# Placing v by transfers, q produced transposed, halves interleaved, and a token mix read from PSUM

## The diff under test

- v: the matmul with a spreading matrix and the masked copy that made vbd are replaced by 16 small DMA transfers per step into a zeroed vbd; three more transfers make chunk-masked copies of v, so that the state growth is one matmul of 272 columns per half instead of four of 68.
- q: the product is computed transposed, [feature, token], in 64-row halves of PSUM, one matmul per group, contraction half and sequence half; the transposes of q and the copy after them go.
- State growth, scores and the state's part of the attention's output alternate between the two sequence halves. PSUM is laid out anew, with two pairs of banks, and the pairs of VectorE operations for the two halves become one.
- Token mix: ScalarE scales the PSUM tile by 1 - mu twice (for xk and xr), one token shifted, and VectorE adds mu times the PSUM tile. The hT tile and the difference tile go.
- The order and the lags of the stages change on all engines.

```diff
+            def place_v(k, q):
+                for n in range(NC):
+                    for j in range(J):
+                        sp_eng.dma_start(vbd[j * C:(j + 1) * C, q, :, n, j, 0:HD],
+                                         vaug[n * C:(n + 1) * C, q, :, NC - 1, j, 0:HD], ...
+                                         ).then_inc(v_placed[q], 16)
+            def mask_v(k, q):
+                sp_eng.wait_ge(A["vaug"], upto(k))
...
+                for n in range(NC - 1):
+                    sp_eng.dma_start(vaug[0:(n + 1) * C, q, :, n], vaug[0:(n + 1) * C, q, :, NC - 1], ...
+                                     ).then_inc(v_masked[q], 16)
...
-                transposes(psT, f1.h, f1.s["hTp"])
+                bank_free(f2.s["xk"], k - 4)
+                bank_free(f2.s["xr"], k - 4)
+                transposes(psT1, f1.h, f1.s["hTp"])
...
             def attn_T(k, q):
                 pe.wait_ge(A["h"], upto(k))
-                bank_free(f2.s["hT"], k - 2)
+                bank_free(f1.s["xk"], k + 1)
+                bank_free(f1.s["xr"], k + 1)
...
-                for p in range(2):
-                    last = products(psKVQ[p], lambda ci: h2T[:, ci, p, :], lambda ci: wkvq[:, ci, :])
+                for p in range(2):
+                    last = products(psKV[:, p, :], lambda ci: h2T[:, ci, p, :], lambda ci: wkvq[:, ci, 0:2 * KV])
...
+            def q_product(k, q):
...
                 for g in range(G):
-                    last = tr(psQ[:, g, :], qt[:, g].rearrange("q p n -> q (p n)"), ident[:])
+                    for ci in range(CI):
+                        for p in range(2):
+                            last = mm(psQ[p * KV:(p + 1) * KV, g, :], wkvq[:, ci, (2 + g) * KV:(3 + g) * KV],
+                                      h2T[:, ci, p, :], start=ci == 0, stop=ci == CI - 1, skip_group_check=True)
...
-            def v_spread(k, q):
...
             def state_growth(k, q):
+                pe.wait_ge(v_masked[q], 16 * (NC - 1) * (k // 2 + 1))
...
-                for n in range(NC):
-                    for p in range(2):
-                        last = mm(psS[p * KV:(p + 1) * KV, n, :], kf[0:(n + 1) * C, p, :],
-                                  vaug[0:(n + 1) * C, q, p].rearrange("q j d -> q (j d)"),
+                for p in range(2):
+                    last = mm(psS[p * KV:(p + 1) * KV, :], kf[:, p, :], vaug[:, q, p].rearrange("q n j d -> q (n j d)"),
                                   start=True, stop=True)
...
+            def scores(k, q):
...
                 for n in range(NC):
+                    for p in range(2):
+                        last = mm(psA[:, p, n], kbd[p * KV:(p + 1) * KV, n].rearrange("q j s -> q (j s)"),
+                                  qf[p * KV:(p + 1) * KV, q, :, n * C:(n + 1) * C], start=True, stop=True)
...
+            def attend(k, q):
...
                 for g in range(G):
                     for n in range(NC):
+                        for p in range(2):
+                            last = mm(psO[n * C:(n + 1) * C, p, g * J:(g + 1) * J].rearrange("q j d -> q (j d)"),
+                                      qf[p * KV:(p + 1) * KV, q, g, n * C:(n + 1) * C],
+                                      st[p * KV:(p + 1) * KV, q, n, :], start=False, stop=g == G - 1,
+                                      skip_group_check=True, tile_position=(p * KV, n * C))
...
             def body(stage):
+                stage(ffn_V, 5, f2, f1, 3)
+                stage(output_product, 3)
+                stage(ffn_T2, 4)
+                stage(q_product, 2)
+                stage(ffn_R, 1, f1, f2, -4)
+                stage(state_growth, 2)
+                stage(ffn_V, 1, f1, f2, -4)
+                stage(k_transpose, 2)
+                stage(ffn_K, 4, f2, f1, 3)
                 stage(ffn_T1, 0)
...
+                stage(scores, 2)
+                stage(ffn_R, 4, f2, f1, 3)
+                stage(attend, 2)
                 stage(attn_T, 1)
                 stage(ffn_K, 0, f1, f2, -4)
                 stage(output_transpose, 2)
...
+                stage(kv_product, 1)
...
-                activation(f.hT[:, :, :, 1:], psT, ACT.Copy).then_inc(f.s["hT"], 1)
+                columns = f.w[:].rearrange("q i c p t -> q (i c p) t")
+                activation(columns[:, :, 0], f.carry[:, n], ACT.Copy)
+                for i, omu in enumerate((omuk, omur)):
+                    for ci in range(CI):
+                        last = activation(f.w[:, i, ci, :, 1:], ps[:, ci], ACT.Identity, scale=omu[:, ci:ci + 1])
+                last.then_inc(f.s["w"], 1)
+                act.wait_ge(f.s["w"], upto(k))
+                activation(f.carry[:, n + 1], columns[:, :, P], ACT.Copy).then_inc(f.s["carry"], 1)
...
                 for ci in range(CI):
-                    last = v.scalar_tensor_tensor(out=f.mixed[name][:, q, ci], in0=f.d[:, ci], scalar=mu[:, ci:ci + 1],
-                                                  in1=f.hT[:, ci, :, 0:P], op0=ALU.mult, op1=ALU.add)
+                    last = v.scalar_tensor_tensor(out=f.mixed[name][:, q, ci], in0=ps[:, ci], scalar=mu[:, ci:ci + 1],
+                                                  in1=f.w[:, i, ci, :, 0:P], op0=ALU.mult, op1=ALU.add)
```

More of the change, by code:

```diff
@@ L100, in ffn_buffers @@
             f.s = {s: sem(f"{n}_{s}_done") for s in
-                   ("stats", "mv", "veps", "rstd", "nmr", "h", "hTp", "hT", "edge", "d", "xk", "xr",
+                   ("stats", "mv", "veps", "rstd", "nmr", "h", "hTp", "w", "carry", "xk", "xr",
                     "kp", "relu", "ka", "rp", "th", "vp",
@@ L119, in macaron_program @@
         kf = sb("kf", P, 2, KV)
-        vaug = sb("vaug", P, 2, 2, J, V1)
+        vaug = sb("vaug", P, 2, 2, NC, J, V1)
         kbd = sb("kbd", P, NC, J, C)
-        yq, eq, qt = (sb(n, P, G, 2, KV) for n in ("yq", "eq", "qt"))
-        qf = sb("qf", P, 2, NC, G, C)
+        yq, eq = sb("yq", P, G, P), sb("eq", P, G, P)
+        qf = sb("qf", P, 2, G, P)
         vbd = sb("vbd", P, 2, 2, NC, J, V1)
@@ L135, in macaron_program, with psum @@
         z = sb("z", P, 2, D)
[L137 to L143, removed]
+        def psum(name, banks=1):
+            return ctx.enter_context(nc.psum_tensor(name, [P, banks * 512], F32))
@@ L144, in macaron_program, with by_half @@
+        bank_T, bank_K, bank_R, bank_V = (psum(n) for n in ("bank_T", "bank_K", "bank_R", "bank_V"))
+        bank_A, bank_B = psum("bank_A", 2), psum("bank_B", 2)
+        bank_A0, bank_A1, bank_B0, bank_B1 = (b[:, n * 512:(n + 1) * 512] for b in (bank_A, bank_B) for n in range(2))
+        def by_half(bank):
+            return bank.rearrange("q (c p t) -> q c p t", c=CI, p=2)
         psR = bank_R[:, :].rearrange("q (p d) -> q p d", p=2)
         psV = bank_V[:, :].rearrange("q (p d) -> q p d", p=2)
-        psQ = bank_Q[:, :].rearrange("q (g t) -> q g t", g=G)
@@ L147, in macaron_program @@
[L147 to L153, removed]
@@ L154, in macaron_program @@
-        psW = bank_1[:, :].rearrange("q (p d) -> q p d", p=2)
+        psK = bank_K[:, :].rearrange("q (c n) -> q c n", c=CI)
+        psT1, psT2, psTA = by_half(bank_T[:, :]), by_half(bank_T[:, :]), by_half(bank_T[:, :])
+        psQ = bank_B0.rearrange("q (g t) -> q g t", g=G)
+        psKV = bank_B1[:, 0:4 * KV].rearrange("q (p n) -> q p n", p=2)
+        psKT = bank_B1[:, 0:P]
+        psS = bank_B1[:, 0:NC * VW]
+        psO = bank_B[:, :].rearrange("q (p n) -> q p n", p=2)[:, :, 0:G * VW].rearrange("q p (h d) -> q p h d", d=V1)
@@ L156, in macaron_program @@
+        psA = bank_A[:, :].rearrange("q (p c n) -> q p c n", p=2, c=NC)
+        psOT = by_half(bank_A1)
+        psW = bank_A1.rearrange("q (p d) -> q p d", p=2)
         ffn_loaded, kv_loaded, w_loaded = sem("ffn_loaded"), sem("kv_loaded"), sem("w_loaded")
@@ L186, in macaron_program @@
         loads.append((wq_raw[:], Wq.rearrange("(o q) c -> q o c", q=P)))
-        for dst, src in ((bq_rep, bq), (bo_rep, bo), (beta_rep, beta), (gamma_rep, gamma)):
+        for dst, src in ((bo_rep, bo), (beta_rep, beta), (gamma_rep, gamma)):
             loads.append((dst[:], row(src).broadcast_to([P, D])))
+        for p in range(2):
+            for j in range(J):
+                q0 = p * KV + j * HD
+                loads.append((bqT[q0:q0 + HD], bq.rearrange("(j g f) -> j f g", j=J, g=G)[j]))
         for gp in range(2):
@@ L257, in store @@
                 sp_eng.dma_start(out_dram[k // NT, k % NT], x3[:, q]).then_inc(stored[q], 16)
+            def mask_v(k, q):
+                sp_eng.wait_ge(A["vaug"], upto(k))
+                if isinstance(k, int) and k == 0:
+                    sp_eng.wait_ge(consts, 3)
+                for n in range(NC - 1):
+                    sp_eng.dma_start(vaug[0:(n + 1) * C, q, :, n], vaug[0:(n + 1) * C, q, :, NC - 1],
+                                     allow_slow_non_contiguous=True).then_inc(v_masked[q], 16)
+            def place_v(k, q):
+                for n in range(NC):
+                    for j in range(J):
```

(233 more changed lines are left out.)

123 lines of the change are left out of this document (45 added, 78 removed), and 3 rows, old and new, of the table A.

## The program it belongs to

```
def ffn(x):
    x_prev = concatenate([zeros(B, 1, C), x[:, :-1]], axis=1)
    xr = mu_r * x + (1 - mu_r) * x_prev
    xk = mu_k * x + (1 - mu_k) * x_prev
    return sigmoid(xr @ W_r.T) * (square(relu(xk @ W_k.T)) @ W_v.T)

def attn(x):                                   # 16 heads of 16, 4 heads of k and v
    q, k, v = x @ Wq + bq, (x @ Wk + bk) @ Wc @ We, (x @ Wv + bv) @ Wc @ We
    qf, kf = elu(q) + 1, elu(k) + 1            # k and v repeated 4 times over the heads
    num = einsum("bhsf,bhsfd->bhsd", qf, cumsum(einsum("bhsf,bhsd->bhsfd", kf, v), axis=2))
    den = einsum("bhsf,bhsf->bhs", qf, cumsum(kf, axis=2)) + 1e-6
    return layernorm(x + (num / den) @ Wo + bo) * gamma + beta

x = x + 0.5 * ffn(layernorm(x))
x = x + attn(layernorm(x))
x = x + 0.5 * ffn(layernorm(x))
```

## Where the time went without the edit

| | |
|---|---|
| time, median of 3 | 787.8 us (787.26 to 788.05) |
| the profiled execution's own time | 789.75 us |
| its span | 788.0 us |
| granted TensorE clock, mean | 0.991 |
| busy: TensorE matmul | 758.0 us (96%) |
| busy: TensorE weight load | 633.2 us (80%) |
| busy: VectorE | 652.4 us (83%) |
| busy: ScalarE | 365.7 us (46%) |
| busy: GpSimd | 389.9 us (49%) |
| chain that ended last, on TensorE | 93% |
| between two starts of the second block's bank_K product (400.70 and 423.86 us) | 23.16 us |

### One profiled run, no edit

The page is one execution under the profiler, slowest core; times in us unless marked ns, Lnnn a source line. Parts: engine busy times, 40 slices in busy tenths (PEclk is TensorE's granted clock), DMA queues, the critical chain, the costliest instruction groups (busy, mean ns, idle before and its releaser), DMA issues.

```text
span 788.0 us, 22463 instructions
## 1 busy us (share of the span) xinstructions
PE 758.0 (96%) x8127; PEld 633.2 (80%) x8127; DVE 652.4 (83%) x1934; ACT 365.7 (46%) x737; POOL 389.9 (49%) x703
## 2 busy tenths in 40 slices
PE   5699999999999999999999999999999999999994
PEld 4477888888888888888888888888888888888773
DVE  4379878899888889888888988888898888898772
ACT  2244445454454544445545454454544545444332
POOL 4245555545545454555645455555455465544431
PEclk9899999999999999999999999999999999999998
DMA  5000000000000000000000000000000000000000
GB/s 155 13 16 15 15 15 27 30 28 27 23 3 27 27 27 27 27 13 13 27 27 27 27 27 6 20 27 27 27 27 27 0 27 27 13 13 13 15 15 27
DMA packets 20889, 19.12 MB, mean 24 GB/s; under 512 B 2688, under 2 KB 20864, under 8 KB 20864
## 3 DMA queue, kind: packets, MB, share of 16 engines
q1 hardware_dynamic: 20864, 18.78, 7.6%
HBM read 10.39 MB, written 8.39 MB: 24 GB/s over the span
## 4 chain that ended last, share of the span: by engine, by line
PE 93%; DVE 3%; POOL 1%; issue 1%; ACT 1%; DMA 0%; SPq 0%; POOLq 0%; DVEq 0%; ACTq 0%
PE bank_K L312 15%; PE bank_R L312 14%; PE bank_V L312 14%; PE bank L312 7%; PE bank L432 6%; PE bank_T L323 6%; PE bank_KV L312 5%; PE bank_Q L312 5%; PE bank_KV L418 4%; PE bank L408 4%; PE bank_KV L445 2%; PE bank_Q L445 2%; PE bank_KV L450 2%; PE bank_Q L450 2%; PE bank L323 2%; PE bank_Q L394 2%
## 5 line engine op out<-in xcount | busy, mean ns | idle before, releaser
L312 PE MATMUL bank_K<-f_xk,wkT 128*128 128x256 f32 x512 | 126.5, 392 | 4.3 <-DVE f_xk L692 4.3
L312 PE MATMUL bank_R<-wrT,f_xr 128*128 128x256 f32 x512 | 123.2, 384 | 0.0
L312 PE MATMUL bank_V<-wvT,f_ka 128*128 128x256 f32 x512 | 121.3, 380 | 0.0
L935 POOL TENSOR_TENSOR x<-x,f_t 128x512 f32<-128x512 f32 x32 | 44.0, 1376 | 144.9 <-DVE f_t L704 144.9
L312 PEld LDWEIGHTS bank_K<-f_xk,wkT 128*128 128x128 f32 x512 | 97.9, 197 | 17.7 <-DVE f_xk L692 5.0
L312 PEld LDWEIGHTS bank_R<-wrT,f_xr 128*128 128x128 f32 x512 | 96.8, 194 | 15.1
L312 PEld LDWEIGHTS bank_V<-wvT,f_ka 128*128 128x128 f32 x512 | 94.9, 190 | 11.9
L692 DVE SCALAR_TENSOR_TENSOR f_xk<-f_d,muk,f_hT 128x256 f32<-128x256 f32 x128 | 85.1, 706 | 3.4
L692 DVE SCALAR_TENSOR_TENSOR f_xr<-f_d,mur,f_hT 128x256 f32<-128x256 f32 x128 | 84.8, 720 | 0.0
L522 ACT ACTIVATE f_hT<-bank_T 128x512 f32<-128x512 f32 x64 | 38.2, 597 | 85.7 <-PE bank_T L323 85.7
L941 POOL TENSOR_TENSOR h2b<-h,bo_rep 128x512 f32<-128x512 f32 x32 | 43.8, 1369 | 41.2 <-ACT h L502 41.2
(11 more groups left out here) (131 smaller groups left out, 1617.1 us busy)
## 6 DMA issues: line engine op xcount, KB each, us to landing
x_in<-in_L_attn_x_dram SPq DMA_DIRECT2D x32, 256.0 KB, 2.7
out_dram<-x SPq DMA_DIRECT2D x32, 256.0 KB, 2.2
wk_raw<-in_L_ffn_W_k_dram SPq DMA_DIRECT2D x1, 256.0 KB, 3.0
wr_raw<-in_L_ffn_W_r_dram SPq DMA_DIRECT2D x1, 256.0 KB, 3.9
wv_raw<-in_L_ffn_W_v_dram SPq DMA_DIRECT2D x1, 256.0 KB, 3.9
wq_raw<-in_L_attn_Wq_dram SPq DMA_DIRECT2D x1, 256.0 KB, 3.1
wo_p<-in_L_attn_Wo_dram SPq DMA_DIRECT2D x8, 32.0 KB, 3.8
bq_rep<-in_L_attn_bq_dram SPq DMA_DIRECT2D x1, 128.0 KB, 3.3
```

The costliest lines, as they stand in the source:

```text
L312: last = mm(out_of, lhs_of(ci), rhs_of(ci), start=ci == 0, stop=ci == CI - 1)
L935: g_.tensor_tensor(x3[:, q], x2[:, q], f2.t1[:], ALU.add).then_inc(f2.s["y"], 1)
```

## On the chip

The edit saved 6.0% of the run time.

| | before | after |
|---|---|---|
| time, median | 787.92 us (787.26 to 793.08, 4 runs) | 741.14 us (737.96 to 742.99, 4 runs) |
| ratio to before, 95% interval | | 0.9398 [0.9363, 0.9432] |
| span of the profiled execution | 788.0 us | 741.2 us |
| busy: TensorE / VectorE / ScalarE / GpSimd | 758.0 / 652.4 / 365.7 / 389.9 us | 697.4 / 497.7 / 426.5 / 362.1 us |
| one step in the steady state | 23.16 us | 21.14 us |

The account below looks back on a forecast made before the run. TensorE was taken to set the pace, with VectorE and ScalarE slack. Terms gave -1.6 us per step, perfect halves about -2.8; with 0.3 stall allowed, -1.9 between the overlaps times 32 is -60: 728 us, range 692 to 800.

Parts of the forecast that it names:

- two halves of the array would run side by side: TensorE's half-column matmuls: with overlap the step shrinks, by 1.6 us at 1.5 times the speed, about 2.8 if perfect.
- The TensorE terms: Step's TensorE time: -1.42 - 2.9 + 0.95 + 2.6 - 0.31 - 0.55 = -1.6 us.
- State growth: TensorE, each step: halves going 1.5 times as fast take 0.61 us instead of 0.92.
- scores: TensorE, each step: halves going 1.5 times as fast take 1.09 us instead of 1.64.
- The q product: TensorE, each step: q columns, 1.95 us in the old form, produced transposed on half columns, 2.6 us with overlap.
- its price without overlap: Transposed q product on TensorE: twice the streaming, 3.9 us, if two halves do not overlap.
- The stall on the transposes' bank: Shared PSUM bank: transposed h stays some 5 us before the next transposes may write; 0.3 us stall per step allowed.
- -1.9 us times 32 is -60: Whole kernel: a saving between the two overlap cases, -1.9 us per step, over all 32 steps.
- The counter-case: TensorE halves do not overlap: +0.5 us and 0.3 us bank stall per step, about 813 us; slower was given 0.18.

## Afterwards

### Why the prediction was right, and where it was off

- **The outcome and its cause.** Forecast were 728 us, with 692 to 800 as range, because two halves of the array would run side by side; measured were 741.14. The cause is shown: with the same matmuls run half after half the kernel took 800.36 us, slower than the 787.92 of before, and its step 23.21 us instead of 21.14. Without the alternation no gain is left. Taking the q transposes and the spreading of v off TensorE (1.42 us per step) only pays for the transposed q product, which takes 3.25 us when its halves follow one another and 1.90 when they alternate. What the new order of the stages is worth by itself was not run.
- **The TensorE terms.** State growth was forecast at 0.61 us and scores at 1.09, since halves were expected to go 1.5 times as fast when they overlap; measured 0.61 and 1.10. The q product was put at 2.6 and took 1.90. Of these 0.7 us, 0.43 come from its price without overlap, forecast as 3.9 and measured as 3.25; in part because the forecast had added the durations of the old product's two halves (2.9 us), which overlap, where their starts give 2.59. The rest is that its halves went 1.7 times as fast and not 1.5.
- **The attention's output.** It was counted as unchanged and lost 0.55 us (2.44 to 1.89). The alternation of its state part is only 0.15 of them: run half after half, this part took 0.96 us instead of 0.81, and the whole output 2.04. The other 0.40 stay without alternation. What remains is that the masked products and the state products now form two groups, where before they formed four in turn, so that TensorE changes less often between 128-row and 64-row matmuls; no run isolated this.
- **What was missed against it.** Full-array products directly behind matmuls on part of the array take longer: 1.92, 1.92 and 1.83 us instead of 1.73, in all 0.48 us per step. Putting the q product and the state growth next to each other, so that one stretch on half columns per step goes, cut the step by 0.34 us and the time to 730.42 us: bank_V lost its 0.10 us, bank_R 0.09, the two groups themselves 0.15. So for the two products beside these groups the cause is shown to be their neighbours; for the third, behind the scores, it is argued. The Trainium skill, "TensorEngine Tiling (Array Packing)", under "Key Properties", says that a change of tiling mode drains the engine, and that tiles run independently. Both agree with these traces, 0.34 us per step for one stretch less, and 1.90 against 3.25 us for the q product; no row shows the drain itself.
- **The stall on the transposes' bank.** 0.3 us per step were allowed for the bank that now stays taken through eight operations. No such stall recurs in the steady state: the mix operations that read PSUM take 472 ns, not the 700 assumed. The kernel with the old mix, which frees the bank after one copy, has the same step of 21.12 us and took 744.20 us.
- **Where the 13 us went.** The weak place of the forecast is its product, "-1.9 us times 32 is -60". The saving per step was near, -2.02 measured, though partly by luck: the two changes that the forecast left out, -0.55 and +0.48 us, nearly cancel. But only 27 steps run at that pace: from the third step's output product (92.05 us before, 96.77 after) to the thirtieth's (717.37 and 667.68). They bring 625.3 - 570.9 = 54.4 us. The head grew by 4.7 and the tail by 2.9 us (73.5 instead of 70.6), which leaves 46.8.
- **Why the head grew.** The transfers of v were left out of the sum. In the first three steps their chain of 10 to 11 us isn't hidden, and TensorE waits 9.8 us in all ahead of the product that needs them. With the transfers left out the head is 11.7 us shorter, the tail 2.5, and the kernel takes 729.56 us, close to the 728 of the forecast, which had no term for them.
- **The counter-case.** If halves did not overlap, the forecast was 813 us; the run without alternation, which keeps the cheaper state growth, gave 800.36. Its argument was that the state growth before alternated between halves without gain, 57 ns per instruction. That was a poor guide: there the number of rows changed with every chunk of 32 tokens. In one matmul of 272 columns per half the same work takes 0.61 instead of 0.92 us. Whether it was the changing rows that kept it from overlapping was not isolated.

### What to carry to other kernels

Where TensorE sets the pace, matmuls that fill half of the array's columns or rows are worth issuing alternately for two halves, each on its own part; the order alone was worth 59 us of 800 here. Where the matmuls already fall on different quarters of the columns, as in the state's part, it brought only 0.15 of 0.96 us. Put groups that use the same part of the array next to each other: one stretch on half columns less saved 0.34 us per step. When a saving per step is multiplied out, count only the steps at the steady pace, and price a chain of small transfers by its length in the first steps, where nothing hides it.

### What the hardware showed that was not expected

The time of a VectorE operation went with where it reads and with what GpSimd did meanwhile. In the run with the old mix, in order of time (start us, duration us, engine, line, operation, count):

```profile
405.43 0.88 DVE L702 SCALAR_TENSOR_TENSOR f_xk<-f_d,muk,f_hT 128x256 f32<-128x256 f32 x2
407.93 1.89 DVE L702 SCALAR_TENSOR_TENSOR f_xr<-f_d,mur,f_hT 128x256 f32<-128x256 f32 x2
408.24 1.29 POOL L922 TENSOR_TENSOR x<-x_in,f_t 128x512 f32<-128x512 f32 x1 [0.22 <-DVE f_t L714]
```

The pair that ran beside a GpSimd addition took 1.89 us, the pair without one 0.88; between 300 and 380 us every step shows one pair of 1.89 beside these additions and three of 0.88. In the kernel after, where one of the two inputs comes from PSUM, a pair took the same beside an addition:

```profile
403.71 1.28 POOL L930 TENSOR_TENSOR x<-x,f_t 128x512 f32<-128x512 f32 x1
404.11 0.86 DVE L706 SCALAR_TENSOR_TENSOR f_xk<-bank_T,muk,f_w 128x256 f32<-128x256 f32 x2
```

This would account for the means of 706 ns before and 472 ns after. It is read from the traces alone; no run isolated it.

Second, one transfer of 4 KB lands in 1.8 us (median), but 16 issued one after the other on one queue need 10.2 to 11.2 us; one issue alone holds the queue for 0.597 us (median).
